# Weighted values on POOL: d innermost, the weights broadcast inside, a stepped output, and values left in their natural order

## The chip, the cores and the metric

One Trainium2 chip, 8 NeuronCores, the same program on each. The cores exchange nothing: each computes 256 of the 2,048 tokens of the result, and recomputes for its own batch what those need. The metric is the device time of the slowest core, in microseconds.

## The reference, cut to what matters

A two-layer mixer on x of shape (2, 1024, 128). Layer 0 is a linear attention, gated by the feed-forward block below; layer 1 is a causal softmax attention with ALiBi, gated by a second feed-forward block. The change touches the attention *inside a token* in layer 0's feed-forward block, in which the 16 heads of one token attend to each other (H = 16 heads, HD = 8 numbers each):

```python
h = _rmsnorm(x, gamma1)
q = (h @ Wq + bq).reshape(b, t, H, HD)
kv = ((h @ Wdown + bdown) @ Wup + bup).reshape(b, t, H, 2 * HD)
k, v = jnp.split(kv, 2, axis=-1)
att = jax.nn.softmax(jnp.einsum('bthd,btgd->bthg', q, k) / np.sqrt(HD), axis=-1)
out = jnp.einsum('bthg,btgd->bthd', att, v).reshape(b, t, D)
x = x + (out @ Wo + bo)
```

After this come an RMS norm, a gate over 8 experts and the experts' matmuls, then silu, the product with layer 0's attention, and the new x. Layer 1 starts from that x.

## The kernel before, in words

Tokens lie on the 128 partitions, in 8 tiles of 128 (NT = 8). Every tile passes through the whole of layer 0 on every core. Each engine has its own list of steps, written out by hand in one order, and waits on semaphores; the engines' lists are interleaved, so that several tiles are in flight. Nothing is reordered at run time: what stands behind a waiting step on its engine waits too.

For tile t of layer 0 the steps around the change are:

1. TensorE `project(t)` (L1111) makes q, k and v of the tile in PSUM; VectorE `token_qkv(t)` (L540) scales them, adds the bias and writes them to `qkv`, 384 numbers a token, in one of four buffers.
2. POOL (GpSimd) `products_qk(t)` (L1938) multiplies q and k for all pairs of heads, in two halves of 1024 products a token. q is broadcast along the innermost axis, k lies "by place" (d outermost, head innermost), and the output `prod` is written without gaps.
3. TensorE `sum_scores(t)` (L1165) adds the products over d, VectorE takes the maximum (L546) and subtracts it (L552), ScalarE takes the exponential into `att` (L1605).
4. POOL `products_av(t, part)` (L1947), twice per tile, multiplies the weights of 8 heads with the values: 8 x 8 x 16 = 1024 products a token, in the order (h, d, g). Before the change the innermost axis is g: weights and values are both read along g, the weights repeat over d, and the output has no gaps.
5. VectorE `weighted(t, part)` (L568) adds those products over g into PSUM, `normalise_heads` (L576) divides by the sums; TensorE transposes (L1129) and projects (L1135, L1136); then the norm, whose root is POOL's `root_square` (L1953), the gate (L590 and on), the experts (L1150), the new x, and for layer 1 the root of its variance, POOL's `root_variance` (L1957).

So POOL has, for each of 8 tiles, four long instructions (two of L1938, two of L1947) and two short ones, in one list: products_qk(t+1) or (t+2) stands ahead of products_av(t), and the roots stand in between. After tile 7 POOL has only short steps left.

For values to lie by place (d, g), `folded_weights` on VectorE writes the values' columns of the folded weights `w_ffn` and of the bias `b_tok` transposed: L475 and L479 read with a step, and k's columns have their own instructions (L474, L478). This happens once, near 11 us, and TensorE's `project` waits for all eight steps of the preparation (`prep_ok`).

## Time and profile before

| what | us |
|---|---|
| median of 3 runs | 179.89 (178.58 to 184.06) |
| the profiled execution, its own time | 179.1 |
| span of its slowest core (core 5), first to last instruction | 177.3 |
| spans of the eight cores | 174.0 to 177.3 |
| POOL busy / VectorE busy / TensorE busy, on core 5 | 85.9 / 136.2 / 143.9 |

The profile is of one execution; times in its rows are counted from the first instruction. The time of the execution is 1.8 us more than the span. A line number is that of the kernel before; POOL's spans are rough.

### The profile page before, as it was taken

Reading aid. Unit: us, or ns where it says so; the run is one execution under the profiler, and the core shown is the slowest. Engines: PE = TensorE matmul, PEld = TensorE weight load, DVE = VectorE, ACT = ScalarE, POOL = GpSimd, SP = SyncE. Lnnn points to the kernel's source line nnn. Section 1 sums busy time; section 2 is a strip of 40 time slices with the busy share of each in tenths; the row PEclk is TensorE's granted clock in tenths of the full one; section 3 lists DMA queues with packets and bytes.
Section 4 is the critical chain, followed back from the end, with each engine's and each line's share of the span. In section 5 each row is a group of like instructions: output and inputs, shape, how many; then the busy total and the mean of one; then the engine's idle time right before and its main releaser. Section 6 shows DMA issues by size and latency. Waiting matters only on the chain.

```text
span 177.3 us, 3626 instructions; the slowest of 8 cores (174.0 to 177.3 us)
## 1 busy us (share of the span) xinstructions
PE 143.9 (81%) x1101; PEld 99.2 (56%) x1101; DVE 136.2 (77%) x392; ACT 91.8 (52%) x275; POOL 85.9 (48%) x63
## 2 busy tenths in 40 slices
PE   0075999999998989995971885879889989899981
PEld 0041777797784847582830642316546665777770
DVE  2176956899988979899799999586999998786122
ACT  2105424505364645574757564455656986347740
POOL 8308698499999999999967021101010110000000
PEclk9999999999999999999998588555999999999997
DMA  4829900000000000002101454000002313100000
GB/s 92 126 69 298 215 6 0 4 0 0 0 2 0 0 4 0 5 21 44 67 31 61 133 141 97 33 0 4 1 0 93 111 27 102 42 1 5 4 18 16
DMA packets 8133, 8.30 MB, mean 47 GB/s; under 512 B 4237, under 2 KB 6990, under 8 KB 8102
## 3 DMA queue, kind: packets, MB, share of 16 engines
q1 hardware_dynamic: 7538, 7.50, 15.6%
q10 hardware_dynamic: 576, 0.56, 2.4%
q8 instruction: 10, 0.16, 0.4%
q14 instruction: 9, 0.07, 0.1%
HBM read 6.51 MB, written 1.51 MB: 45 GB/s over the span
## 4 chain that ended last, share of the span: by engine, by line
PE 34%; POOL 31%; DVE 15%; issue 11%; DMA 5%; ACT 1%; ACTq 0%; SPq 0%; DVEq 0%; POOLq 0%
POOL prod L1947 17%; POOL prod L1938 9%; PE p_S L1242 5%; DMA b_qkv<-in_b_qkv 4%; PE p_M L1150 4%; PE p_C L1165 3%; PE p_M L1271 3%; DVE m L737 3%; PE p_F L1290 2%; PE p_M L1268 2%; DVE prod L734 2%; POOL rms L1953 2%; PE p_C L1300 1%; POOL rstd L1957 1%; PE p_X L1214 1%
## 5 line engine op out<-in xcount | busy, mean ns | idle before, releaser
L1947 POOL TENSOR_TENSOR prod<-att,qkv 128x1024 f32<-128x1024 f32 x16 | 37.3, 2347 | 0.0
L1938 POOL TENSOR_TENSOR prod<-qkv 128x1024 f32<-128x1024 f32 x16 | 30.6, 1929 | 4.5 <-DVE qkv L540 4.5
L1165 PE MATMUL p_C<-prod,w_a 128*128 128x256 f32 x128 | 30.5, 391 | 0.0
L1706 ACT ACTIVATE prod<-p_M 128x386 f32<-128x386 f32 (+1 forms) x42 | 21.2, 537 | 10.1 <-PE p_M L1271 8.9
L1165 PEld LDWEIGHTS p_C<-prod,w_a 128*128 128x128 f32 x128 | 24.5, 197 | 3.1
L734 DVE CUSTOM_DVE_ANT_0 prod<-p_S,masks 128x512 f32<-128x512 f32 x32 | 21.0, 687 | 4.5 <-PE p_S L1242 4.4
L1242 PE MATMUL p_S<-ka,qa 75*128 75x512 bf16 x48 | 19.4, 415 | 4.7 <-DVE m L734 3.2
L568 DVE TENSOR_REDUCE p_B<-prod 128x64 f32<-128x1024 f32 x16 | 19.2, 1218 | 1.0 <-POOL prod L1947 0.8
L1663 ACT ACTIVATE em<-p_M,ge 128x128 f32<-128x128 f32 x64 | 18.4, 499 | 2.6 <-issue 2.4
L1150 PE MATMUL p_M<-w_b,x_T 128*128 128x512 f32 x32 | 17.9, 689 | 0.0
L1271 PE MATMUL p_M<-qa,ka 78*128 78x128 bf16 (+5 forms) x168 | 15.4, 219 | 0.3 <-ACT prod L1706 0.2
L1271 PEld LDWEIGHTS p_M<-qa,ka 78*128 78x128 bf16 (+1 forms) x168 | 12.9, 103 | 4.3 <-issue 1.8
L1242 PEld LDWEIGHTS p_S<-ka,qa 75*128 75x128 bf16 x48 | 4.9, 103 | 15.1 <-issue 14.5
L1957 POOL TENSOR_TENSOR rstd<-ve,half 128x1 f32<-128x1 f32 x8 | 4.3, 535 | 17.7 <-DVE ve L636 17.7
L737 DVE TENSOR_REDUCE m<-p_S 128x1 f32<-128x512 f32 x16 | 10.5, 683 | 1.4 <-PE p_S L1242 1.2
L1290 PE MATMUL p_F<-prod,vg 128*32 128x128 f32 (+2 forms) x384 | 11.3, 258 | 0.0
L1953 POOL TENSOR_TENSOR rms<-ms,half 128x1 f32<-128x1 f32 x8 | 4.3, 540 | 14.1 <-DVE ms L583 13.9
L1290 PEld LDWEIGHTS p_F<-prod,vg 128*32 128x32 f32 x384 | 9.2, 110 | 1.9 <-issue 0.7
L608 DVE TENSOR_REDUCE p_X<-em 128x128 f32<-128x1024 f32 x8 | 9.8, 1221 | 0.1
L1268 PE MATMUL p_M<-masks 128*128 128x386 bf16 x26 | 9.4, 363 | 0.5 <-ACT prod L1706 0.3
L1150 PEld LDWEIGHTS p_M<-w_b,x_T 128*128 128x128 f32 x32 | 6.6, 227 | 5.6 <-issue 5.4
L1045 PE MATMUL p_B<-down 64*128 64x256 f32 x2 | 1.2, 712 | 9.3 <-DMA b_qkv<-in_b_qkv 9.3
(213 smaller groups left out, 285.6 us busy)
## 6 DMA issues: line engine op xcount, KB each, us to landing
ka<-split_k SPq DMA_DIRECT2D x24, 96.0 KB
w_c<-in_w_c SPq DMA_DIRECT2D x1, 768.0 KB
split_k<-parts_k SPq DMA_DIRECT2D x6, 128.0 KB, 1.8
w_b<-in_w_b SPq DMA_DIRECT2D x1, 644.0 KB
split_q<-parts_q SPq DMA_DIRECT2D x18, 32.0 KB, 1.7
qa<-split_q SPq DMA_DIRECT2D x2, 288.0 KB
x_sb<-in_x SPq DMA_DIRECT2D x1, 384.0 KB, 9.1
b_ffn<-in_b_ffn SPq DMA_DIRECT2D x1, 320.0 KB
```

The lines of the kernel that those rows point to most:

```text
L568: nc.vector.tensor_reduce(o_ps[:, part * D // 2:(part + 1) * D // 2].rearrange("p (h d) -> p h d", d=HD), prod[:, t % 2, 1, part * HALF:(p ...
L734: nc.vector.tensor_tensor_reduce(masked[:, u % 2, :], unit_bank(u), mask_qk, 1.0, LOWEST, ALU.add, ALU.max, dst).then_inc(s_max, 1)
L737: nc.vector.tensor_reduce(dst, unit_bank(u), AX.X, ALU.max).then_inc(s_max, 1)
L1150: last = nc.tensor.matmul(m_bank[k], x2_T[:, t % 2, :], w_b[:, B_WE + k * BANK:B_WE + (k + 1) * BANK], start=True, stop=True)
L1165: last = nc.tensor.matmul(c_sc.rearrange("p (h g) -> p h g", g=H), ident, products[:, d], start=(d == 0), stop=(d == HD - 1))
L1242: nc.tensor.matmul(unit_bank(u), qa[0:ROW_MAX, qt, head], ka[0:ROW_MAX, piece, head, :], start=True, stop=True).then_inc(s_ps, 1)
L1271: last = nc.tensor.matmul(e_bank(u)[:, at:at + wide], ka[0:rows, piece, head, k * P:(k + 1) * P], qa[0:rows, qt, head, first:], start=not ...
L1290: last = nc.tensor.matmul(p_F[32 * j:32 * (j + 1), first:P], vg[:, TP * piece + k, head, :], pr[:, slot, at:at + wide], start=(k == 0), st ...
L1663: last = nc.scalar.activation(em[:, t % 2, :, e], p_M[:, e * D:(e + 1) * D], ACT.Copy, scale=ge[:, t % 2, e:e + 1])
L1706: nc.scalar.activation(pr[:, u % (2 * QUAD), 0:wide], e_bank(u)[:, 0:wide], ACT.Exp).then_inc(e_ok, 1)
L1938: nc.gpsimd.tensor_tensor(dst[:, :, d, :], q[:, :, d].unsqueeze(3).broadcast_to([P, H, HD // 2, H]), k[:, d, :].unsqueeze(1).broadcast_to( ...
L1947: nc.gpsimd.tensor_tensor(prod[:, t % 2, 1, part * HALF:(part + 1) * HALF].rearrange("p (h d g) -> p h d g", g=H, d=HD), w.unsqueeze(2).br ...
```

## The change

`products_av` iterates over (h, g, d) instead of (h, d, g). The weights are now broadcast along the innermost axis (8 long), the values are read in their natural order (g, d), which has no gaps, and each product is written to the same place in `prod` as before: its output steps 16 elements (64 bytes) from one product to the next. What reads `prod` is unchanged. Since values are now wanted in natural order, `folded_weights` needs no transposed columns: four VectorE instructions become two that are twice as wide, and the count that `project` waits for falls from 8 to 6.

```diff
             def folded_weights():
                 g1 = cols[:, V_G1:V_G1 + 1]
-                by_place = lambda ap: ap.rearrange("p (g d) -> p d g", d=HD)
                 v.wait_ge(prep_ps, 1)
-                nc.vector.tensor_scalar(w_ffn[:, D:2 * D], p_B[:, 0:D], g1, None, ALU.mult).then_inc(prep_ok, 1)
-                nc.vector.tensor_scalar(w_ffn[:, 2 * D:3 * D].rearrange("p (d g) -> p d g", d=HD),
-                                        by_place(p_B[:, D:2 * D]), g1, None, ALU.mult).then_inc(prep_ok, 1)
+                nc.vector.tensor_scalar(w_ffn[:, D:3 * D], p_B[:, 0:2 * D], g1, None, ALU.mult).then_inc(prep_ok, 1)
                 v.wait_ge(prep_ps, 2)
-                nc.vector.tensor_tensor(b_tok[:, D:2 * D], p_F[:, 0:D], b_qkv[:, D:2 * D], ALU.add).then_inc(prep_ok, 1)
-                nc.vector.tensor_tensor(b_tok[:, 2 * D:3 * D].rearrange("p (d g) -> p d g", d=HD), by_place(p_F[:, D:2 * D]),
-                                        by_place(b_qkv[:, 2 * D:3 * D]), ALU.add).then_inc(prep_ok, 1)
+                nc.vector.tensor_tensor(b_tok[:, D:3 * D], p_F[:, 0:2 * D], b_qkv[:, D:3 * D], ALU.add).then_inc(prep_ok, 1)
...
             def project(t):
                 pe.wait_ge(xT_ok, t_group(t) + 1)
-                pe.wait_ge(prep_ok, 8)
+                pe.wait_ge(prep_ok, 6)
...
                 w = att[:, t % 2, part * HALF // HD:(part + 1) * HALF // HD].rearrange("p (h g) -> p h g", g=H)
-                val = qkv[:, t % QKV_BUFS, 2 * D:3 * D].rearrange("p (d g) -> p d g", d=HD)
-                nc.gpsimd.tensor_tensor(prod[:, t % 2, 1, part * HALF:(part + 1) * HALF].rearrange("p (h d g) -> p h d g", g=H, d=HD),
-                                        w.unsqueeze(2).broadcast_to([P, half_h, HD, H]),
-                                        val.unsqueeze(1).broadcast_to([P, half_h, HD, H]), ALU.mult).then_inc(p2_ok, 1)
+                val = qkv[:, t % QKV_BUFS, 2 * D:3 * D].rearrange("p (g d) -> p g d", d=HD)
+                nc.gpsimd.tensor_tensor(prod[:, t % 2, 1, part * HALF:(part + 1) * HALF].rearrange("p (h d g) -> p h g d", g=H, d=HD),
+                                        w.unsqueeze(3).broadcast_to([P, half_h, H, HD]),
+                                        val.unsqueeze(1).broadcast_to([P, half_h, H, HD]), ALU.mult).then_inc(p2_ok, 1)
```

No step changes its place in any engine's list. The one place where the number of instructions differs is VectorE's preparation of the weights, ahead of the statistics of tiles 2 to 7 (BN_STATS); this is the list before and after, line numbers shifted by the edit:

```order
 L467 TENSOR_SCALAR b_tok<-b_qkv 128x128
 L468 COPY b_tok<-b_qkv 128x8
-L474 TENSOR_SCALAR w_ffn<-p_B,w_a 128x128
-L475 TENSOR_SCALAR w_ffn<-p_B,w_a 128x128
-L478 TENSOR_TENSOR b_tok<-p_F,b_qkv 128x128
-L479 TENSOR_TENSOR b_tok<-p_F,b_qkv 128x128
+L473 TENSOR_SCALAR w_ffn<-p_B,w_a 128x256
+L475 TENSOR_TENSOR b_tok<-p_F,b_qkv 128x256
 L447 BN_STATS st<-x_sb 128x6 x6
```

Four instructions of 128 columns became two of 256, and the statistics move up behind them. On POOL the list keeps its length; the first rows of the products, before the change:

```order
12 L1919 TENSOR_TENSOR rstd<-ve,half 128x6
13 L1922 TENSOR_TENSOR nmr<-nm,rstd 128x6
14 L1927 TENSOR_TENSOR rms<-vr,half 128x6
15 L1938 TENSOR_TENSOR prod<-qkv 128x16x64 x4
16 L1947 TENSOR_TENSOR prod<-att,qkv 128x1024 x2
```

and the same rows of the changed kernel, where the output pattern of the last one is 8 x 16 x 8 instead of one run of 1024:

```order
12 L1914 TENSOR_TENSOR rstd<-ve,half 128x6
13 L1917 TENSOR_TENSOR nmr<-nm,rstd 128x6
14 L1922 TENSOR_TENSOR rms<-vr,half 128x6
15 L1933 TENSOR_TENSOR prod<-qkv 128x16x64 x4
16 L1942 TENSOR_TENSOR prod<-att,qkv 128x8x16x8 x2
```

Nothing moved there; in the changed kernel the weighted products are L1942, the score products L1933.

## Rows read from the trace of the kernel before

**Rows 1.** The page, parts 1 and 4: busy us by engine; the chain's shares by line.
```profile
PE 143.9 (81%) x1101; PEld 99.2 (56%) x1101; DVE 136.2 (77%) x392; ACT 91.8 (52%) x275; POOL 85.9 (48%) x63
...
POOL prod L1947 17%; POOL prod L1938 9%; PE p_S L1242 5%; DMA b_qkv<-in_b_qkv 4%; PE p_M L1150 4%; PE p_C L1165 3%; PE p_M L1271 3%; DVE m L737 3%; PE p_F L1290 2%; PE p_M L1268 2%; DVE prod L734 2%; POOL rms L1953 2%; PE p_C L1300 1%; POOL rstd L1957 1%; PE p_X L1214 1%
```
**Rows 2.** Stretches of the span: start:end, length, busy us (instructions) by engine, granted TensorE clock, DMA.
```profile
33.50:41.90 8.40, 8.01 (x45) 6.64 (x44) 7.25 (x16) 3.20 (x10) 8.38 (x4) 1.00 0.01 2
41.90:79.30 37.40, 35.29 (x176) 26.40 (x175) 33.52 (x94) 20.26 (x79) 37.27 (x25) 1.00 0.02 4
79.30:96.60 17.30, 11.17 (x47) 6.95 (x45) 15.32 (x45) 10.98 (x42) 15.11 (x11) 0.99 0.15 45
96.60:104.00 7.40, 6.16 (x17) 3.82 (x17) 6.98 (x22) 3.46 (x14) 1.08 (x2) 0.56 0.54 148
104.00:122.00 18.00, 14.01 (x49) 6.03 (x49) 14.81 (x50) 9.89 (x35) 1.75 (x3) 0.66 0.18 46
122.00:177.30 55.30, 47.60 (x696) 33.96 (x694) 38.64 (x106) 32.57 (x77) 1.62 (x3) 0.96 0.12 34
```
**Rows 3.** POOL's products by line: duration ns min/median/max, first and last start, shape.
```profile
L1947 POOL TENSOR_TENSOR prod<-att,qkv x16: 2332/2346/2360, 25.8 to 93.7; 128x1024 f32<-128x1024 f32 x16
L1938 POOL TENSOR_TENSOR prod<-qkv x16: 1921/1925/1979, 16.7 to 81.2; 128x1024 f32<-128x1024 f32 x16
```
**Rows 4.** POOL's timeline at the start: start, us, instruction; the memsets.
```profile
0.34 0.10 POOL L2095 MEMSET const-uint8-127<- 128x1 uint8 x1
0.74 3.51 POOL L1911 MEMSET vg<- 128x4096 f32 x1 [0.29 <-POOLq L2095]
4.30 0.31 POOL L1913 MEMSET vg<- 128x128 f32 x1
```
**Rows 5.** POOL's timeline, tile 0's weighted products and what follows; idle before in brackets.
```profile
25.79 4.66 POOL L1947 TENSOR_TENSOR prod<-att,qkv 128x1024 f32<-128x1024 f32 x2
33.52 3.83 POOL L1938 TENSOR_TENSOR prod<-qkv 128x1024 f32<-128x1024 f32 x2 [3.07 <-DVE qkv L540]
```
**Rows 6.** Waits in 79.3 to 96.6 us: POOL's only long one (total, times, longest).
```profile
POOL rms L1953 <- DVE ms L583: 1.7, 1, 1.7
```
**Rows 7.** VectorE's timeline, the preparation of the weights.
```profile
10.55 0.35 DVE L474 TENSOR_SCALAR w_ffn<-p_B,w_a 128x128 f32<-128x128 f32 x1 [0.65 <-PE p_B L1045]
10.82 0.34 DVE L475 TENSOR_SCALAR w_ffn<-p_B,w_a 128x128 f32<-128x128 f32 x1
11.40 0.29 DVE L478 TENSOR_TENSOR b_tok<-p_F,b_qkv 128x128 f32<-128x128 f32 x1 [0.24 <-PE p_F L1047]
11.61 0.37 DVE L479 TENSOR_TENSOR b_tok<-p_F,b_qkv 128x128 f32<-128x128 f32 x1
11.90 1.25 DVE L447 BATCH_NORM_STATS2 st<-x_sb 128x6 f32<-128x128 f32 x6
```
**Rows 8.** VectorE's groups by line in 37 to 97 us: busy us, mean ns, idle before.
```profile
L552 DVE TENSOR_TENSOR att<-p_C,mx 128x256 f32<-128x256 f32 x6 | 2.5, 422 | 0.1
```
**Rows 9.** TensorE's timeline around the end of POOL's products; idle before in brackets.
```profile
90.48 1.88 PE L1150 MATMUL p_M<-w_b,x_T 128*128 128x512 f32 x4
94.44 0.33 PE L1129 MATMUL p_F<-w_a,o_n 128*128 128x128 f32 x1 [2.09 <-DVE o_n L576]
97.36 0.47 PE L1175 MATMUL p_X<-w_a,xs 128*128 128x128 f32 x1 [2.59 <-ACT xs L1568]
...
101.13 2.85 PE L1150 MATMUL p_M<-w_b,x_T 128*128 128x512 f32 x4
...
111.53 3.75 PE L1150 MATMUL p_M<-w_b,x_T 128*128 128x512 f32 x4
```

## The prediction

> **What bounds the kernel now.** I read the page first for the share of each engine and for the chain that ended last. POOL is busy for only 85.9 us of the 177.3 us span, yet its two kinds of products are the two largest entries of the chain, 17% and 9% of the span [rows 1]. So POOL is not a limit on average; it must be the limit of one stretch. Next I cut the span into stretches [rows 2]. From 33.5 to 79.3 us POOL has no gap (8.38 of 8.40 us, then 37.27 of 37.40), and from 79.3 to 96.6 us it is busy for 15.11 of 17.30. After that it hardly appears: the other 80 us belong to TensorE and VectorE. The same rows show how little room is under POOL. From 41.9 to 79.3 us TensorE is busy for 35.29 of 37.40 us and VectorE for 33.52. A faster POOL there meets TensorE after 2.1 us.
>
> Third, I asked for the durations of the two kinds of products [rows 3]. Both multiply 1024 pairs per partition. The weighted ones take 2346 ns, within 2332 to 2360 whatever else runs beside them; the score ones take 1925 ns, also steady. The work is equal, and VectorE's or TensorE's load does not show, so what differs must be the walk through memory: the score products broadcast an operand along the innermost axis, the weighted ones along a middle axis.
>
> **The weighted products.** The change gives the weighted products the inner broadcast of the score products, but with a run of 8 rather than 16, and with an output that steps 64 bytes. No row of before shows the three together, so I bound the new duration from both sides. The nearest row is L1938, 1925 ns: same engine, type and count, an inner broadcast, one gapless input. The stepped write is shown by one row only: the memset L1913 writes 128 elements at steps of 128 bytes in 0.31 us, against 3.51 us for 4096 elements without gaps (L1911), with 0.10 us for a memset of one element [rows 4]. Taking 0.10 us off each, a stepped element costs 0.21 / 127 = 1.65 ns and a gapless one 3.41 / 4095 = 0.83 ns. If writing runs beside reading, 1024 stepped writes need 1.7 us, less than the 1925 ns that the score products need anyhow: the lower bound is 1.7 us and the step is hidden. If the extra 0.82 ns is added to each product, it costs 0.84 us: 2.77 us with the broadcast's gain, 3.19 us without it, the upper bound. I take 1925 ns, since it is the nearest row and the price of the step fits under it; both ends stay for the range.
>
> So I take 2346 - 1925 = 0.42 us off each of 16 instructions, 0.84 us per tile. What it is worth, stretch by stretch:
>
> - Tile 0's pair ends at 30.45 us, and POOL then idles for 3.07 us until VectorE writes the next q, k, v [rows 5]: 0.
> - 33.5 to 41.9 us, one pair, 0.84 us less on POOL; TensorE has 0.39 us of idle [rows 2]. I take 0.3.
> - 41.9 to 79.3 us, eight of them, 3.37 us less on POOL; TensorE's idle is 2.11 us, VectorE's 3.88 [rows 2]. TensorE's list is in order and some of its waits are for VectorE or ScalarE, which a faster POOL does not cure, so I take about 60% of its idle: 1.3.
> - 79.3 to 96.6 us, four of them, 1.68 us less on POOL. VectorE has 1.98 us of idle [rows 2], and POOL itself waits 1.7 us for VectorE's mean square [rows 6]; part of the saving only lengthens that wait. I take half: 0.8.
>
> What is late next is TensorE in the middle stretch and VectorE in the last. Behind 96.6 us nothing of this change works, and the start moved forward passes on to the end.
>
> **The preparation.** L474 and L475 run from 10.55 to 11.16 us, L478 and L479 from 11.40 to 11.98 [rows 7]. The first pair is covered: L478 waits 0.24 us for TensorE all the same. The second stands directly ahead of the statistics of tiles 2 to 7 (L447), behind which POOL's roots and TensorE's transposes come. One instruction of 256 columns that reads PSUM takes 0.42 us (L552) [rows 8], against 0.58. The gain is 0.15 us, 0 if the wider one costs as much as the two, 0.2 if it runs like the narrow pair's first with little added. I take 0.2 with rounding; the lower count of `project`'s wait changes nothing, for that wait is not the last.
>
> **Sum.** 0.2 + 0 + 0.3 + 1.3 + 0.8 = 2.6 us. The profiled execution took 179.1 us (span 177.3, 1.8 around it), so 176.5 us. That execution lies 0.8 us below the median of the three runs shown, 179.89; the forecast stands for a run like the profiled one. The most that the same sum can give is 0.2 + 0.4 + 2.1 + 1.7 = 4.4 us, 174.7; the least, with the old duration, is 0.
>
> **The rivals.**
>
> *The step is paid for (slower).* The write of each product goes to another place 64 bytes on, and POOL's loop can be held up by it instead of hiding it. The place is L1947, the price 0.84 us a product from the memsets, and it decides as soon as the duration passes 2346 ns. With 2.77 us, each of the fourteen later products is 0.42 us longer. In 33.5 to 79.3 us POOL has no gap, so ten of them add 4.2 us whole; of the last four's 1.7 us, the 1.7 us wait for VectorE [rows 6] takes about half, which leaves 0.9. Tile 0's pair goes into the 3.07 us idle. With the preparation's 0.2 off, 179.1 + 4.9 = 184.0 us. With 3.19 us it would be 0.84 each: 179.1 + 8.4 + 2.5 - 0.2 = 189.8 us. For it: L1913 really takes twice as long per element as L1911. Against it: even so, 1.65 ns a write is below the 1.88 ns that a score product takes per element, and one short memset is a thin base, in which a longer start would look the same. The Trainium skill (SBUF — State Buffer, "Specifications (TRN2)") speaks for this rival: memory is kept in lines of 16 bytes, at least two accesses to a line are needed for the full rate, and every crossing to a new line costs. The output before touches each line four times in a row, the new one once; by that rule the change pays on each of 1024 products, and L1913 agrees with it, though no row shows a stepped write beside two reads.
>
> *Nothing is gained per product (no change).* What makes the score products quicker may be the longer run of 16, or the shorter run of 8 and the step may cost just what the broadcast gives. L1947 then stays near 2346 ns, and only the preparation's 0.2 is left: 178.9 us. For it: half the run means twice as many restarts of the pattern. Against it: 1925 and 2346 ns are 18% apart for the same count, and the inner broadcast is the one thing in the inputs that L1938 has and L1947 lacks. The Trainium skill (GPSIMD Engine Reference, "3.1 Elementwise — side-by-side cycle accounting") speaks for it: two input streams share one read port, about 2.5 cycles an element is the floor, and no pattern would go below it. The trace differs: L1938 is well below L1947 at the same count, so no common floor holds both.
>
> *The clock comes back too (faster by more).* TensorE's granted clock is 1.00 until 79.3 us, 0.56 of 2.4 GHz from 96.6 to 104.0 and 0.66 until 122 [rows 2], a mixture of its two levels, 2.4 and 1.2 GHz. Just ahead of the fall TensorE sat idle for 2.09 and 2.59 us [rows 9]. If the quicker POOL fills these gaps, the experts' groups of L1150 behind them take 1.88 us instead of 2.85 and 3.75: 0.97 + 1.87 = 2.8 us more, 173.7 us. Against it: both gaps end at VectorE's or ScalarE's results, and VectorE is busy for 15.32 of 17.30 us there [rows 2], so they will shrink but hardly vanish.
>
> **How the numbers follow.** The forecast has 0.53, of which 0.09 lies beyond the 2% line: its own range, 174.7 to 178.9 us, is the sum with both bounds of each term. The clock on top has 0.13. Nothing gained has 0.09. The paid step has 0.25: the row that speaks for it is the only one about stepped writes, and the page names the same thing. A change of 2%, about 3.6 us, is what a measurement of this kernel can tell from none. Faster is the clock's 0.13 and 0.09 of the forecast, 0.22; the same is 0.44 and 0.09, 0.53; slower is 0.25. The range takes the forecast's whole, most of the clock's case below and the paid step at 2.77 us with some room, but not at 3.19 us: 173.5 to 186.0 us.
>
> **What would show it right or wrong.** The duration of the weighted products (L1942 in the changed kernel) tells the cases apart at once: near 1.93 us for the forecast, near 2.35 for no gain, 2.77 or more for the paid step. With 1.93, POOL should show gaps in the middle stretch, with TensorE or VectorE as their releasers, TensorE's busy share there should rise from 94% towards 98%, and the last weighted product should end some 2.5 us earlier than 96.0 us. Two VectorE instructions of 0.4 us should stand where four stood. The forecast is wrong if the products get quicker and their end does not move (then VectorE's order was the limit, not POOL), or if their end moves and the total does not (then the time is lost behind 96.6 us, in the clock or in layer 1).

## The result, and the profile after

| what | before | after |
|---|---|---|
| median of 13 runs each, us | 179.47 (178.58 to 185.49) | 178.30 (177.81 to 184.68) |
| ratio after / before, 95% interval | | 0.9947 (0.9932 to 0.9963) |
| the profiled execution, its own time, us | 179.1 | 178.24 |
| span of its slowest core, us | 177.3 (core 5) | 176.5 (core 6) |

The ratio leaves out the few runs in which one die ran longer than the other at a lower clock. It says 0.95 us faster: the forecast's direction, about a third of its 2.6 us, and within the 2% that was called no change.

The page of the changed kernel, parts 1 and 4, to be read against [rows 1]:

```profile
PE 145.3 (82%) x1101; PEld 99.6 (56%) x1101; DVE 135.4 (77%) x390; ACT 91.8 (52%) x275; POOL 80.1 (45%) x63
...
POOL prod L1942 10%; POOL prod L1933 8%; PE p_S L1237 6%; PE p_M L1145 4%; DMA b_qkv<-in_b_qkv 4%; PE p_C L1160 4%; PE p_M L1266 3%; PE p_M L1263 3%; PE p_F L1285 2%; DVE m L732 2%; PE p_S L1058 2%; DVE p_B L563 2%; DVE prod L729 2%; POOL rms L1948 2%; PE p_C L1295 1%
```

POOL is busy for 5.8 us less, 16 times 0.37, and the weighted products' share of the chain that ended last falls from 17% to 10%. The two kinds of products by line, the answer to [rows 3]:

```profile
L1942 POOL TENSOR_TENSOR prod<-att,qkv x16: 1972/1976/1994, 24.6 to 91.7; 128x1024 f32<-128x1024 f32 x16
L1933 POOL TENSOR_TENSOR prod<-qkv x16: 1928/1934/2040, 15.7 to 79.5; 128x1024 f32<-128x1024 f32 x16
```

The weighted products now take 1976 ns, just above the score products. The stretches of [rows 2], same cuts, up to 104 us:

```profile
33.50:41.90 8.40, 8.00 (x46) 6.57 (x45) 8.32 (x16) 2.83 (x8) 7.07 (x4) 1.00 0.01 2
41.90:79.30 37.40, 35.89 (x177) 26.48 (x175) 34.84 (x97) 21.30 (x83) 35.93 (x24) 1.00 0.02 4
79.30:96.60 17.30, 11.00 (x43) 6.94 (x43) 15.52 (x46) 11.02 (x41) 12.04 (x10) 0.98 0.18 52
96.60:104.00 7.40, 6.83 (x20) 3.75 (x19) 6.35 (x24) 3.23 (x14) 1.08 (x2) 0.58 0.66 159
```

POOL has gaps now, as the prediction asked for: 1.33 us in the first stretch, 1.47 in the second. TensorE's busy share of the second rose from 94% to 96%, where 98% was the mark. But VectorE went from 7.25 to 8.32 of 8.40 us in the first stretch, which the prediction did not foresee. POOL's timeline there, and VectorE's (start, us, instruction; idle before in brackets):

```profile
32.89 3.83 POOL L1933 TENSOR_TENSOR prod<-qkv 128x1024 f32<-128x1024 f32 x2 [4.42 <-DVE qkv L535]
36.67 3.90 POOL L1942 TENSOR_TENSOR prod<-att,qkv 128x1024 f32<-128x1024 f32 x2
41.98 3.82 POOL L1933 TENSOR_TENSOR prod<-qkv 128x1024 f32<-128x1024 f32 x2 [1.41 <-DVE qkv L535]
...
89.23 0.54 POOL L1948 TENSOR_TENSOR rms<-ms,half 128x1 f32<-128x1 f32 x1 [1.72 <-DVE ms L578]
89.74 3.90 POOL L1942 TENSOR_TENSOR prod<-att,qkv 128x1024 f32<-128x1024 f32 x2
```

```profile
38.45 0.29 DVE L492 TENSOR_TENSOR bdks<-p_M,w_a 128x128 f32<-128x128 f32 x1
38.65 1.95 DVE L496 TENSOR_SCALAR bdks<-w_a,kv_sum 128x16 f32<-128x16 f32 x1
40.51 0.41 DVE L541 TENSOR_REDUCE mx<-p_C 128x16 f32<-128x256 f32 x1
40.96 0.42 DVE L547 TENSOR_TENSOR att<-p_C,mx 128x256 f32<-128x256 f32 x1
41.30 0.61 DVE L535 SCALAR_TENSOR_TENSOR qkv<-p_B,rms,b_tok 128x384 f32<-128x384 f32 x1
```

L496 (L501 before) multiplies a mask of 16 columns by the sums of the keys for layer 0's linear attention. It has 16 numbers a partition and takes 1.95 us, about the time of one weighted product. POOL's pair runs from 36.67 to 40.57; its first product ends at 38.64, and the second has started at 38.59. L496 begins at 38.65, just behind this seam between the two, and ends 0.03 us behind the pair. Everything behind it on VectorE comes later: the maximum L541, the subtraction, and the next q, k, v (L535), for which POOL then waits 1.41 us. The same two instructions in the kernel before:

```profile
37.30 4.66 POOL L1947 TENSOR_TENSOR prod<-att,qkv 128x1024 f32<-128x1024 f32 x2
...
39.27 0.41 DVE L501 TENSOR_SCALAR bdks<-w_a,kv_sum 128x16 f32<-128x16 f32 x1
```

There the first product ends at 37.30 + 2.35 = 39.65; the mask begins 0.38 us ahead of that and ends at 39.68. On all eight cores of before it ends 0.03 us behind the first product and takes 0.41 to 1.17 us; on five of them it begins 1.97 or 1.98 us behind the start of the pair, on three earlier. On all eight of after it begins at the same place, 1.98 or 1.99 us behind the start; but there the second product has started at 1.92 or 1.93, and the mask ends 0.03 us behind that one and takes 1.95 or 1.96. The mean difference is 1.34 us a core.

TensorE's timeline around the end of POOL's products, the answer to [rows 9]:

```profile
92.77 0.33 PE L1124 MATMUL p_F<-w_a,o_n 128*128 128x128 f32 x1 [1.73 <-DVE o_n L571]
95.47 0.33 PE L1170 MATMUL p_X<-w_a,xs 128*128 128x128 f32 x1 [2.37 <-ACT xs L1563]
...
99.10 3.62 PE L1145 MATMUL p_M<-w_b,x_T 128*128 128x512 f32 x4
...
110.56 3.75 PE L1145 MATMUL p_M<-w_b,x_T 128*128 128x512 f32 x4
```

The two gaps shrank from 2.09 and 2.59 to 1.73 and 2.37 us and did not vanish. The experts of tile 6 behind them take 3.62 us where core 5 of before took 2.85. Stretches of 2 us (columns as in [rows 2]), first of after on core 6, then of before on core 5:

```profile
94.00:96.00 2.00, 0.33 (x1) 0.14 (x1) 1.97 (x6) 1.08 (x4) 0.26 (x1) 1.00 0.20 66
96.00:98.00 2.00, 1.84 (x8) 1.84 (x8) 1.93 (x6) 0.90 (x5) 0.00 (x0) 0.50 0.34 94
```

```profile
94.00:96.00 2.00, 0.33 (x1) 0.14 (x1) 1.90 (x9) 2.00 (x8) 2.00 (x2) 1.00 0.19 66
96.00:98.00 2.00, 0.47 (x1) 0.18 (x1) 1.92 (x5) 0.71 (x3) 0.53 (x2) 0.56 0.19 66
```

In both the granted clock falls to 0.50 (1.2 GHz) near 96 us; over the eight cores the first fall lies between 93.3 and 96.3 us before and between 93.6 and 96.3 after. Before, TensorE had 0.47 us of work in the 2 us behind the fall; after, its work comes earlier and it has 1.84 us there, at the low level.

How far the gain got is best seen from a few landmarks, each a mean over the eight cores of the profiled execution (us from the first instruction; "score 1, 9, 17" are VectorE's first, ninth and seventeenth of the 48 maxima of layer 1's scores, L729 and L732 after). The last three columns are experiments of the next section:

| landmark | before | after | sums from PSUM | before, TensorE kept busy | after, TensorE kept busy |
|---|---|---|---|---|---|
| first score product starts | 15.72 | 15.40 | 15.41 | 15.40 | 15.20 |
| last weighted product ends | 94.82 | 92.93 | 91.46 | 94.60 | 92.70 |
| last `weighted` ends | 97.83 | 96.45 | 94.97 | 97.60 | 96.22 |
| score 1 | 103.18 | 102.21 | 100.65 | 102.85 | 101.47 |
| score 9 | 109.94 | 109.19 | 107.41 | 110.67 | 109.31 |
| score 17 | 120.80 | 120.82 | 118.10 | 118.85 | 117.43 |
| span | 175.47 | 175.41 | 173.30 | 173.46 | 171.85 |

After against before, the gain is 1.89 us at the last weighted product, 1.38 behind `weighted`, 0.97 at score 1, and nothing at score 17. By the granted clock, TensorE spent 12.7 us at 1.2 GHz between the last `weighted` and score 17 before, and 16.7 after (means over the cores). In this pair of executions the mean span stayed and the slowest fell (177.3 to 176.5). Over the timed runs it is alike: the mean of the eight spans is 175.7 us before and 175.5 after, and the slowest core, which is the metric, gained 0.95. Why the slowest gained more than the mean, no run here shows.

### The profile page after: what moved, and what is told of

Same layout as the page of the kernel before. It is cut to its first block, busy times and chain, and to the rows that moved or that the text cites. A ratio compares the mean times of both kernels' runs of the same rounds, so it can differ in the third digit from the quotient of the medians.

```text
span 176.5 us, 3624 instructions; the slowest of 8 cores (174.4 to 176.5 us)
## 1 busy us (share of the span) xinstructions
PE 145.3 (82%) x1101; PEld 99.6 (56%) x1101; DVE 135.4 (77%) x390; ACT 91.8 (52%) x275; POOL 80.1 (45%) x63
## 4 chain that ended last, share of the span: by engine, by line
PE 38%; POOL 21%; DVE 20%; issue 12%; DMA 5%; ACT 2%; ACTq 1%; SPq 0%; DVEq 0%; POOLq 0%
POOL prod L1942 10%; POOL prod L1933 8%; PE p_S L1237 6%; PE p_M L1145 4%; DMA b_qkv<-in_b_qkv 4%; PE p_C L1160 4%; PE p_M L1266 3%; PE p_M L1263 3%; PE p_F L1285 2%; DVE m L732 2%; PE p_S L1058 2%; DVE p_B L563 2%; DVE prod L729 2%; POOL rms L1948 2%; PE p_C L1295 1%
## 5 line engine op out<-in xcount | busy, mean ns | idle before, releaser
L1933 POOL TENSOR_TENSOR prod<-qkv 128x1024 f32<-128x1024 f32 x16 | 30.7, 1944 | 5.8 <-DVE qkv L535 5.8
L1942 POOL TENSOR_TENSOR prod<-att,qkv 128x1024 f32<-128x1024 f32 x16 | 31.4, 1978 | 1.1 <-ACT att L1600 1.1
L729 DVE CUSTOM_DVE_ANT_0 prod<-p_S,masks 128x512 f32<-128x512 f32 x32 | 21.0, 688 | 5.1 <-PE p_S L1237 4.9
L1145 PE MATMUL p_M<-w_b,x_T 128*128 128x512 f32 x32 | 18.7, 714 | 0.0
L732 DVE TENSOR_REDUCE m<-p_S 128x1 f32<-128x512 f32 x16 | 10.5, 682 | 1.4 <-PE p_S L1237 1.2
L1106 PE MATMUL p_B<-w_ffn,xT 128*128 128x384 f32 x16 | 8.1, 591 | 0.8 <-ACT xT L1569 0.5
```

What stands on the lines that cost most here:

```text
L729: nc.vector.tensor_tensor_reduce(masked[:, u % 2, :], unit_bank(u), mask_qk, 1.0, LOWEST, ALU.add, ALU.max, dst).then_inc(s_max, 1)
L1145: last = nc.tensor.matmul(m_bank[k], x2_T[:, t % 2, :], w_b[:, B_WE + k * BANK:B_WE + (k + 1) * BANK], start=True, stop=True)
L1933: nc.gpsimd.tensor_tensor(dst[:, :, d, :], q[:, :, d].unsqueeze(3).broadcast_to([P, H, HD // 2, H]), k[:, d, :].unsqueeze(1).broadcast_to( ...
L1942: nc.gpsimd.tensor_tensor(prod[:, t % 2, 1, part * HALF:(part + 1) * HALF].rearrange("p (h d g) -> p h g d", g=H, d=HD), w.unsqueeze(3).br ...
```

## The experiments

Each ratio is to the kernel before, with its 95% interval; the changed kernel has 0.9947. "Theory" in the expectations is the one held at the time.

**Which part of the walk is worth what (e1_walks).** The changed kernel, with another walk of the weighted product for each pair of tiles; each writes 1024 products a partition.

```diff
-                nc.gpsimd.tensor_tensor(prod[...].rearrange("p (h d g) -> p h g d", g=H, d=HD),
-                                        w.unsqueeze(3).broadcast_to([P, half_h, H, HD]),
-                                        val.unsqueeze(1).broadcast_to([P, half_h, H, HD]), ALU.mult)
+                if t < 2:
+                    dst, one, two = gapless, inner, vals
+                elif t < 4:
+                    dst, one, two = stepped, vals, vals
+                elif t < 6:
+                    dst, one, two = gapless, vals, vals
+                else:
...
+                nc.gpsimd.tensor_tensor(dst, one, two, ALU.mult)
```

> One kernel with four walks of the weighted products, by tile; what it computes in layer 0's feed-forward block is not the reference's. Tiles 0 and 1: weights broadcast innermost in runs of 8, output without gaps. Tiles 2 and 3: values times values, both read without a broadcast inside, output stepped by 64 bytes. Tiles 4 and 5: values times values, output without gaps. Tiles 6 and 7: weights broadcast innermost in runs of 16, output without gaps. Theory (the broadcast inside gives the time, the step costs next to nothing): about 1.95 to 1.98 us, 2.35, 2.35 and 1.93. Rival (the step costs about 0.4 us, which a still larger gain of the broadcast hides): 1.6 or less for tiles 0 and 1, 2.7 or more for tiles 2 and 3. Rival (a run of 8 instead of 16 makes the whole difference of 0.04 us to the score products): tiles 0 and 1 at 1.98, tiles 6 and 7 at 1.93.

POOL's timeline, one pair of products each for tiles 0, 2, 4 and 7:

```profile
24.78 3.89 POOL L1958 TENSOR_TENSOR prod<-att,qkv 128x1024 f32<-128x1024 f32 x2
...
46.49 3.83 POOL L1958 TENSOR_TENSOR prod<-qkv 128x1024 f32<-128x1024 f32 x2
...
63.80 3.74 POOL L1958 TENSOR_TENSOR prod<-qkv 128x1024 f32<-128x1024 f32 x2
...
89.82 3.82 POOL L1958 TENSOR_TENSOR prod<-att,qkv 128x1024 f32<-128x1024 f32 x2
```

Gapless with the inner broadcast of 8, the pair takes 3.89 us; the changed kernel, stepped, 3.90 or 3.91. Values times values, stepped, it takes 3.83, gapless 3.74. So the 64-byte step costs 0.01 to 0.05 us a product by these pairs (under 0.1 by the single ones, 1.96 against 1.89 in the median), and a run of 16 (3.82) saves some 0.04 on a run of 8. The theory fell in its other half: values times values has no inner broadcast and should have cost 2.35 us, and it took 1.89 to 2.00.

**What makes the old walk slow (e8_walks).** Four more walks, all gapless, in the same places.

```diff
+                middle = w.unsqueeze(2).broadcast_to([P, half_h, HD, H])
+                inner = w[:, :, 0:HD].unsqueeze(3).broadcast_to([P, half_h, HD, H])
+                one, two = ((middle, vals), (by_run(scores), vals), (middle, inner), (keys, vals))[t // 2]
```

> Four more walks of the weighted products by tile, all with an output without gaps; what it computes in layer 0's feed-forward block is not the reference's. Tiles 0 and 1: the walk of the kernel before, the weights in runs of 16 that are repeated 8 times. Tiles 2 and 3: 1024 score products in one run, times values in runs of 128. Tiles 4 and 5: weights repeated as in tiles 0 and 1, times weights broadcast innermost. Tiles 6 and 7: keys times values, each in runs of 128. Theory (two different streams without an inner broadcast cost 2.35, one stream less costs 1.95): 2.35, 2.35, 1.95, 2.35 us. Rival (jumping back every 16 elements is what costs): 2.35, 1.9, 2.35, 1.9 us.

POOL's groups by form (count, busy us, mean ns):

```profile
L1953 POOL TENSOR_TENSOR prod<-prod,qkv 128x1024 f32<-128x1024 f32 x4 | 9.4, 2360 | 0.0
L1953 POOL TENSOR_TENSOR prod<-qkv 128x1024 f32<-128x1024 f32 x4 | 9.4, 2351 | 0.0
L1953 POOL TENSOR_TENSOR prod<-att,qkv 128x1024 f32<-128x1024 f32 x4 | 9.3, 2343 | 0.0
L1953 POOL TENSOR_TENSOR prod<-att 128x1024 f32<-128x1024 f32 x4 | 7.5, 1892 | 0.1
```

Two different streams that both move with every element cost 2.34 to 2.36 us in the mean, whatever they are (old products times values, keys times values, weights times values). With one of the two standing still along the innermost axis it is 1.89. The run that jumps back every 16 elements is not what costs. Together with e1: the price belongs to a second moving stream, and two inputs that are the same stream don't pay it; why not, no run here shows. The Trainium skill (GPSIMD Engine Reference, "3.1 Elementwise — side-by-side cycle accounting") puts a floor of about 2.6 cycles an element under two inputs; 1.89 against 2.35 us for equal counts says that no one floor holds for every pair of inputs.

**Is POOL still the limit (e3_half_av).** Each weighted product covers 4 heads instead of 8; a memset at the start fills the rest, so half of the sums are zero.

```diff
+                few = half_h // 2
-                                        w.unsqueeze(3).broadcast_to([P, half_h, H, HD]),
+                                        w[:, 0:few].unsqueeze(3).broadcast_to([P, few, H, HD]),
```

> The changed kernel with the weighted products of only 4 of each 8 heads: 512 products an instruction instead of 1024, the rest of the product buffer set to 0 once near 7 us, so the attention of half of the heads is left out. Each of the sixteen instructions should take about 1.0 us instead of 1.98. Theory (after the change POOL no longer sets layer 0's pace, VectorE's and TensorE's lists do): of the 14 us taken off POOL less than 1.5 us show, ratio to before 0.985 to 0.996, and POOL waits for qkv and the exponentials instead. Rival (POOL still sets the pace between 33 and 94 us): 5 us or more, ratio below 0.97.

0.9911 (0.9884 to 0.9939), as the theory said. The products take 1.08 us each, which takes 14.3 us off POOL. Counted from the first score product, the last weighted one ends 3.1 us earlier than in the changed kernel, and the time is 0.6 us less (the two memsets, 1.80 us each, cost part of that at the start). So POOL no longer sets the pace of layer 0. The mask of the key sums, here in VectorE's timeline of core 6, with POOL's pair:

```profile
36.81 2.12 POOL L1946 TENSOR_TENSOR prod<-att,qkv 128x512 f32<-128x512 f32 x2
```

```profile
38.78 0.23 DVE L496 TENSOR_SCALAR bdks<-w_a,kv_sum 128x16 f32<-128x16 f32 x1
```

It begins 1.97 us behind the start of the pair, as in the changed kernel, but the pair is nearly over (38.93) and it takes 0.23 us instead of 1.95.

**More VectorE work moved beside POOL's products (e4_early_after).** The q, k, v of tile 2 ahead of the step that rounds layer 1's weights, so that POOL's wait of 4.42 us ends earlier.

```diff
             layer1_weights()
-            ternary_weights()
             token_qkv(2)
+            ternary_weights()
```

> The changed kernel with VectorE's q, k, v of tile 2 moved ahead of the five instructions that round layer 1's weights (2.5 us). POOL's score products of tile 2 can then start about 2.5 us earlier, near 30.4 us. Theory (VectorE's total work up to 96 us is what binds now, and moving it about inside a full stretch gives little): less than 0.7 us, ratio to before 0.991 to 0.997. Rival (the idle 4.4 us of POOL ahead of tile 2 are on the path): 1.5 to 2.5 us, ratio 0.981 to 0.987.

Slower, 1.0112 (1.0070 to 1.0153); both expectations missed. The trace shows why (VectorE, then POOL):

```profile
29.90 2.55 DVE L659 TENSOR_SCALAR w_c<-w_c,inv 128x512 f32<-128x512 f32 x2
32.49 2.31 DVE L661 TENSOR_SCALAR w_c<-w_c 128x1024 f32<-128x1024 f32 x1
```

```profile
30.06 4.18 POOL L1933 TENSOR_TENSOR prod<-qkv 128x1024 f32<-128x1024 f32 x2 [1.84 <-DVE qkv L535]
```

In the changed kernel, where POOL is idle beside them, the two L659 take 0.88 us together and L661 0.69. Beside POOL's products they took 2.55 and 2.31, and POOL's pair was held too, 4.18 us instead of 3.82. It is the same as with the mask: these VectorE TENSOR_SCALARs, from SBUF to SBUF, and a POOL product do not run at the same time. (Those of a single column are not held: L578 takes 0.14 us beside a product.) This case's rows agree here with the Trainium skill (SBUF — State Buffer, "Who interferes with whom"): VectorE and GpSimd share a pair of ports, a `tensor_scalar` can claim it, whoever issues first keeps it for the whole instruction, and the other is blocked.

**The mask taken out of POOL's way (e5_sums_after, e6_sums_before).** The sums are read straight from PSUM by one TENSOR_TENSOR; the copy into SBUF goes. The same edit in the changed kernel and in the kernel before.

```diff
-                nc.vector.tensor_copy(kv_sum[:], m_bank[1][:, D:D + 1]).then_inc(bd_ok, 1)
...
-                v.wait_ge(bd_ok, 1)
-                nc.vector.tensor_scalar(bdks[:, D:D + H], head_mask, kv_sum[:], None, ALU.mult).then_inc(bd_ok, 1)
+                nc.vector.tensor_tensor(bdks[:, D:D + H], m_bank[1][:, D:D + 1].broadcast_to([P, H]), head_mask,
+                                        ALU.mult).then_inc(bd_ok, 2)
```

> The changed kernel with one VectorE instruction of the linear attention's sums (bdks from head_mask and kv_sum, 128 x 16) written so that its varying input comes from PSUM instead of SBUF, and the copy of kv_sum left out. In the changed kernel this instruction takes 1.95 us on all eight cores and ends with the POOL product beside it; in the kernel before it takes 0.41 to 1.17; with the products halved, 0.22. Theory (it is held until POOL's instruction ends, and the quicker products have moved it to the start of such an instruction): it takes 0.3 us or less, POOL's wait of 1.4 us ahead of tile 3's score products goes, and the time falls by 0.7 to 1.4 us against the changed kernel, ratio to before 0.986 to 0.991. Rival (the wait is covered): ratio 0.993 to 0.996.

> The kernel before with the same edit of the sums. Theory (before, POOL has no gap there, and the instruction is held for only 0.2 to 0.9 us): within 0.3% of the kernel before, ratio 0.997 to 1.002. Rival (the edit is worth the same in either kernel): ratio 0.992 to 0.994.

VectorE's and POOL's timelines with the edit in the changed kernel (core 6):

```profile
37.71 0.16 DVE L494 TENSOR_TENSOR bdks<-p_M,w_a 128x16 f32<-128x16 f32 x1
```

```profile
40.16 3.83 POOL L1932 TENSOR_TENSOR prod<-qkv 128x1024 f32<-128x1024 f32 x2 [0.46 <-DVE qkv L534]
```

The mask takes 0.16 us, and POOL's wait for q, k, v falls from 1.41 to 0.46 us. Since the copy is gone it also begins 0.07 us earlier, just ahead of the seam, so this kernel alone does not tell an instruction that is no longer held from one that came in time. The kernel before with the same edit tells it (core 2):

```profile
38.98 0.16 DVE L499 TENSOR_TENSOR bdks<-p_M,w_a 128x16 f32<-128x16 f32 x1
```

```profile
37.07 4.65 POOL L1946 TENSOR_TENSOR prod<-att,qkv 128x1024 f32<-128x1024 f32 x2
```

Here the mask begins and ends inside the first product, which lasts until 39.42, and it takes 0.16 us on all eight cores: it is not held. The input in PSUM makes the difference, and not the operation: in the changed kernel a TENSOR_TENSOR with both inputs in SBUF is held too (L508, 128 numbers on one partition, takes 0.28 us where POOL runs no product and 0.51 to 2.05 beside one), and one with an input in PSUM is not (L571 takes 0.28 or 0.29 either way).

The changed kernel goes to 0.9833 (0.9798 to 0.9867), 2.05 us better and more than expected; the kernel before goes to 0.9989 (0.9969 to 1.0010), nothing, as expected. The held mask is thus a loss of the changed kernel alone. Of the 2.1 us in the table's span, 1.5 are there behind `weighted`; the rest appears between scores 9 and 17, where this kernel also has less of the low clock (12.0 us at 1.2 GHz between `weighted` and score 17, instead of 16.7).

**TensorE kept busy (e2_warm_after, e7_warm_both, e10_warm_before).** Matmuls whose result nobody reads, put into TensorE's waits, to see what the fall of the clock costs. e2 has them only around the first fall; e7 also between the score units and ahead of the second; e10 is e7's edit in the kernel before.

```diff
+            def keep_busy(n, wide=2 * P):
+                pe.wait_ge(sub_ok, NT)
+                for _ in range(n):
+                    nc.tensor.matmul(p_C[:, 2 * P:2 * P + wide], ident, w_a[:, A_LIN:A_LIN + wide], start=True, stop=True)
...
+            keep_busy(3)
             transpose_heads(6)
+            keep_busy(5)
             transpose1(4)
...
             unit_scores(2)
+            keep_busy(1, P)
...
+            keep_busy(4)
             transpose_maxima(0)
```

> The changed kernel with eight more matmuls of 256 columns on TensorE in its two long waits near 92 and 94 us (three ahead of the transpose of tile 6's heads, five ahead of the transpose of layer 1's tile 4), whose results nobody reads. Theory (part of the gain is lost because TensorE falls to half clock in these waits): the granted clock stays at 1.00 until some 103 us, the experts' group of tile 6 takes 1.9 instead of 3.2 to 3.6 us, and the time falls by 0.5 to 1.5 us against the changed kernel, ratio to before about 0.987 to 0.992. Rival (the clock there is off the path, VectorE's list sets the start of layer 1): the clock stays up and the time does not move, ratio 0.994 to 0.996. Rival (the extra work delays TensorE): above 0.996.

> The changed kernel with the unread matmuls of e2_warm_after and further ones between the first scores of layer 1 (ten of 128 columns, four of 256 ahead of the first transpose of the maxima), so that TensorE is never idle for long from 90 to 120 us. Theory (half clock from 94 to 122 us costs what the experts' groups of tiles 6 and 7 take longer, 1.5 and 1.9 us, of which at least half is on the path): the granted clock stays near 1.00, both groups take 1.9 us, and the time falls by 1 to 2.5 us against the changed kernel, ratio to before 0.981 to 0.990. Rival (the unread matmuls delay VectorE's maxima by as much as they give): 0.993 to 1.000, with the clock at 1.00. Rival (the clock falls in spite of them): no better than 0.997, clock near 0.6 in 104 to 122 us.

> The kernel before with the same unread matmuls in TensorE's waits. Theory (the half clock costs the changed kernel about 1 us more than the kernel before, because it falls at the same moment while the work has come 1.4 us further): 3.3 us were won in the changed kernel, so about 2.3 us here, ratio 0.987, 0.982 to 0.991. Rival (the half clock costs both kernels the same, and the saving is lost elsewhere): 3.3 us here too, 0.9815, 0.977 to 0.9825.

e2 gave nothing against the kernel before, 1.0005 (0.9983 to 1.0028), and lost the changed kernel's own 0.5%. The clock and the experts of tile 6 did what the theory said, the time did not. Only the last rival's range holds it, and its reason, a TensorE that is delayed, does not show: score 1 comes earlier than in the changed kernel, at 101.53 us against 102.21. Its stretches on core 6:

```profile
96.00:101.00 5.00, 2.88 (x11) 1.18 (x10) 4.58 (x19) 2.05 (x10) 1.08 (x2) 1.00 0.69 170
101.00:109.00 8.00, 4.78 (x21) 2.56 (x21) 7.70 (x25) 5.58 (x22) 1.21 (x2) 0.88 0.48 108
109.00:113.00 4.00, 4.00 (x6) 0.98 (x4) 1.69 (x7) 1.42 (x7) 0.00 (x0) 0.50 0.01 2
```

The first fall was only put off: the experts of tile 6 took 1.88 us on every core, then the clock fell from 102 to 108 us on, and those of tile 7 took 3.75; scores 9 to 17 take 11.85 us on every core. With all waits filled (e7) it stays up on four cores, and on the other four it falls once, from 102 or 103 us on. The same stretch on core 0 and then on core 1:

```profile
101.00:109.00 8.00, 7.25 (x38) 5.27 (x38) 7.48 (x25) 5.50 (x21) 1.21 (x2) 1.00 0.33 91
```

```profile
101.00:109.00 8.00, 6.65 (x30) 5.14 (x31) 6.16 (x22) 4.69 (x18) 0.54 (x1) 0.79 0.48 114
```

The experts of tiles 6 and 7 take 1.88 and 1.95 us on all cores. What a fall costs can be read here inside one execution: scores 1 to 9 take 7.20 us on the four cores without it and 8.27 to 8.62 on the four with it. The added matmuls seem to have a price of their own: 7.20 is still more than the 6.98 of the changed kernel. e7 has 0.9765 (0.9724 to 0.9806), below its range; e10 has 0.9884 (0.9844 to 0.9925), as the theory said. So filling these waits is worth about 3.3 us to the changed kernel and about 2.1 to the kernel before, that price already paid; it is not the whole price of the half clock, which four cores of e7 and seven of e10 still pay once between 99 and 109 us. And in the table above, with TensorE kept busy in both, the change's gain behind `weighted` reaches the end: 1.38 us there, 1.38 at score 1, 1.36 at score 9, 1.42 at score 17, 1.61 in the span. In the times, 0.9765 over 0.9884 is 0.988, 2.1 us.

**The preparation alone (e11_prep_four).** The two wide instructions split again, in natural order.

```diff
-                nc.vector.tensor_scalar(w_ffn[:, D:3 * D], p_B[:, 0:2 * D], g1, None, ALU.mult).then_inc(prep_ok, 1)
+                nc.vector.tensor_scalar(w_ffn[:, D:2 * D], p_B[:, 0:D], g1, None, ALU.mult).then_inc(prep_ok, 1)
+                nc.vector.tensor_scalar(w_ffn[:, 2 * D:3 * D], p_B[:, D:2 * D], g1, None, ALU.mult).then_inc(prep_ok, 1)
...
-                pe.wait_ge(prep_ok, 6)
+                pe.wait_ge(prep_ok, 8)
```

> The changed kernel with the preparation split again into four instructions of 128 columns, all in natural order, and eight counts to wait for. Theory (the two wide instructions are worth 0.2 us at the first score product, as the prediction's first term says, and pass on in part): the first score product starts 0.1 to 0.3 us later than in the changed kernel, ratio to the kernel before 0.995 to 0.997. Rival (the preparation gives the larger part of the 0.95 us): ratio above 0.998.

0.9971 (0.9953 to 0.9990): at the theory's edge, its interval overlaps that of the changed kernel. The first score product starts at 15.45 us, mean over the cores, against 15.40, less than the theory's 0.1 to 0.3. VectorE's rows tell the term more closely: from the first instruction of the preparation (L474 before, L473 after) to the statistics behind it, seven cores take 1.35 us in the kernel before and 1.19 in the changed one, and here all eight take 1.26.

**Both cures together (e9_sums_warm, e12_sums_warm6).** e9 is e5's and e7's edits in one kernel; e12 adds `keep_busy(6)` ahead of `unit_scores(0)`.

> The changed kernel with both cures together: the key sums taken from PSUM, so that the VectorE instruction no longer waits for a weighted product of POOL, and the unread matmuls in TensorE's waits. The first alone gave 0.9833 of the kernel before, the second alone 0.9765; the changed kernel is 0.9947. Theory (two separate losses, one ahead of the end of POOL's products and one behind it): the ratios multiply, 0.9833 x 0.9765 / 0.9947 = 0.965, so 0.960 to 0.972, with the instruction of the key sums near 0.16 us and the clock above 0.98. Rival (both cures fill the same idle time): no better than the unread matmuls alone, 0.973 to 0.981.

> The combination of the run before with six more unread matmuls in one place: TensorE's wait of 1.80 us for VectorE behind the experts of tile 6. In the combination this wait was left empty, the granted clock fell behind it on every core (0.61 and 0.53 from 100 to 104 us on core 0), and the stretch from the first maximum to the ninth took 8.36 us instead of the 6.76 that it takes with the key sums alone. Theory (the combination gave 0.9731 and not 0.965 because the half clock came back in that wait): the clock stays at 1.00, the stretch takes 7.0 to 7.4 us, and the ratio is 0.964 to 0.970. Rival (what the combination lacks is idle time that both cures fill): 0.971 to 0.976, whatever the clock does.

e9 has 0.9731 (0.9699 to 0.9763), 174.29 us, the quickest kernel of this study with a tight interval; but the ratios do not multiply, and the rival's range holds it. Part of e5's gain was less of the low clock, as said, and that cannot be won twice: between scores 9 and 17, where e5 gains 0.94 us on the changed kernel, e7 and e9 take 8.12 and 8.13 us. Its clock also fell once more on every core, between 100 and 103 us, behind a wait of 1.80 us for VectorE that was left empty. In e12 the clock stays up there on all eight cores (the same 2 us on core 0, first e9, then e12), and scores 1 to 9 take 6.99 us instead of 8.36:

```profile
100.00:102.00 2.00, 1.77 (x7) 1.28 (x7) 1.80 (x6) 1.85 (x9) 0.00 (x0) 0.61 0.46 122
```

```profile
100.00:102.00 2.00, 1.84 (x10) 1.19 (x8) 1.37 (x6) 1.11 (x5) 0.30 (x1) 1.00 0.50 116
```

What stands in that wait in e12, from TensorE's timeline:

```profile
98.44 2.75 PE L1300 MATMUL p_C<-w_a 128*128 128x256 f32 x12
```

But the six added matmuls (a row of twelve instructions) last 2.75 us in a wait of 1.80, and score 1 comes 0.60 us later behind `weighted` than in e9. e12 has 0.9729 (0.9626 to 0.9833): the clock's part of the theory held, the gain in time is not resolved.

## Why the prediction was right in kind and wrong in size

- **The duration.** Forecast 1925 ns, measured 1976; the saving is 0.37 us a product instead of 0.42. The step is hidden, as argued, and the paid step fell (e1: under 0.1 us, where the rival had 0.84); the rule of the Trainium skill that spoke for it (SBUF — State Buffer, "Specifications (TRN2)") is not borne out by these writes. The reason given, the inner broadcast, holds in e8's form: what is saved is a second moving stream.
- **The preparation, 0.2.** On VectorE's timeline, against [rows 7], the wide b_tok instruction takes the 0.42 us that [rows 8] gave:

```profile
9.72 0.48 DVE L473 TENSOR_SCALAR w_ffn<-p_B,w_a 128x256 f32<-128x256 f32 x1 [0.65 <-PE p_B L1040]
10.58 0.42 DVE L475 TENSOR_TENSOR b_tok<-p_F,b_qkv 128x256 f32<-128x256 f32 x1 [0.37 <-PE p_F L1042]
```

  From its first instruction to the statistics the preparation takes 0.16 us less on seven cores (0.18 in the mean over all), which is the forecast's 0.15 to 0.2. The first score product starts 0.32 us earlier; the other 0.14 is an earlier start of the preparation in this execution.
- **33.5 to 41.9 us, 0.3: this step failed.** From tile 2's score products to tile 3's it takes 9.10 us instead of 8.39, on every core: 0.71 lost, not 0.3 gained. (Counted from the first score product it is 0.92, 25.88 against 24.96; the other 0.21 lies ahead of tile 2's, where the cores of one and the same kernel differ by 0.8 to 1.2 us.) The step took TensorE's idle as the only limit and VectorE's instructions as fixed. But the mask of the key sums had been held by POOL's products all along, 0.41 to 1.17 us for 0.2 of work. When the first product of the pair became 0.37 us shorter, its seam moved just ahead of the mask, which then waited for the whole second one. With the sums from PSUM the same stretch takes 8.14 us, 0.25 less than before: the forecast's 0.3, had VectorE not been held.
- **41.9 to 79.3 us, 1.3.** From the score products of tile 3 to those of tile 7 it takes 35.66 us instead of 37.37: 1.71 gained, within TensorE's 2.11 us of idle, of which the step had taken 60%.
- **79.3 to the last weighted product, 0.8.** 16.01 us instead of 16.79: 0.78. The number is right and the wait named is not: POOL still waits 1.72 us for VectorE's mean square, as in [rows 6], and what was not gained went into its wait for VectorE's variance, from 0.40 to 1.11 us (before, then after). That taking half came out right is in part luck.

```profile
86.32 0.54 POOL L1957 TENSOR_TENSOR rstd<-ve,half 128x1 f32<-128x1 f32 x1 [0.40 <-DVE ve L636]
```

```profile
85.03 0.54 POOL L1952 TENSOR_TENSOR rstd<-ve,half 128x1 f32<-128x1 f32 x1 [1.11 <-DVE ve L631]
```

- **The end of the products.** By these stretches the change gains 0.18 - 0.71 + 1.71 + 0.78 = 1.96 us; in this pair of executions the products end 1.89 us earlier, where 2.6 was forecast. Of that, 0.51 goes at once, since `weighted` stands behind VectorE's own list (1.38 left): VectorE late next, as said.
- **"Behind 96.6 us nothing of this change works, and the start moved forward passes on to the end": this failed too.** The clock fell at about the same time, 93 to 96 us in either kernel, while the work had come 1.4 us further, so more of it ran at 1.2 GHz, 16.7 us instead of 12.7 up to score 17; the experts of tile 6 and later TensorE work took longer. The gain shrinks from 1.38 us behind `weighted` to 0.97 and to nothing at score 17 in the traces, and to 0.95 in the times. With TensorE kept busy it passes on whole, which is the evidence that the clock is the cause. It is not a clean one: up to score 17 e10 still has 3.0 us at 1.2 GHz and e7 1.7. Nor does every gain ahead of the fall get lost: with the sums from PSUM, and the same empty waits, 2.86 us behind `weighted` are still 2.70 at score 17. The prediction had the clock as a rival on the other side only (gaps that close give it back); that gaps which merely shrink can make it worse was not weighed, though its last sentence names a loss in the clock among the signs of being wrong. By the mean over the cores the traces put the loss at all of 1.38 us and the timed runs at some 1.2; by the slowest core the timed runs put it at some 0.4, and e10 against e7 at 1.2 with intervals about as wide. Its exact size stays open.

With the mask out of the way and TensorE kept busy, e9 against the kernel before with TensorE kept busy (0.9731 over 0.9884) leaves 0.9845, 2.7 us, with 0.3 and 0.4% of uncertainty on the two ratios, so some 1.8 to 3.6 us: about what the sum had forecast. In their traces the clock still falls between 98 and 109 us, on all eight cores of e9 and on seven of e10.

## What to carry to other kernels

When one engine's long instructions get shorter, look at what the other engine does beside them: an instruction that is held by a neighbour's gets in at the seam between two of them, so moving the seam by 0.4 us can cost a whole instruction (1.95 us here for 16 columns). In a trace such a wait shows as an instruction far too long for its size that ends just behind one of its neighbour (0.03 us here); here a form with one input in PSUM was not held. And a gain ahead of a fall of TensorE's clock should be followed landmark by landmark to the end before it is counted.

## What the runs showed of the hardware that was not expected

- A POOL product of 1024 pairs takes 2.33 to 2.40 us with two different moving streams and 1.89 to 2.04 with one of them standing still, or with the same stream twice; an output at 64-byte steps adds less than 0.1 us.
- A VectorE TENSOR_SCALAR of 128x16, SBUF to SBUF, takes 0.22 to 0.23 us where the POOL product beside it is nearly over and 1.95 where one has just begun; a TENSOR_TENSOR of that shape with an input in PSUM (0.16 us) is not held; a TENSOR_TENSOR of 1x128 with both inputs in SBUF (L508) is, 0.51 to 2.05 us instead of 0.28. POOL is held in turn: 4.18 us for a pair that takes 3.82.
- Unread matmuls at 13 places in TensorE's list keep the granted clock of the changed kernel at 0.983 to 0.995 over the span instead of 0.934 to 0.947; one fall between scores 1 and 9 makes that stretch 1.1 to 1.4 us longer. They are worth 2.1 us in the kernel before, 3.3 in the changed one; filling only the first of the waits puts the fall off and is worth nothing.
